# A mixing pipeline in which the second mixing stands one group later, with copies and loads placed anew

## The edit

In step g TensorE now issues the row filters of g, the second mixing of g-3 and the first mixing of g-1; ScalarE and VectorE follow that order. GpSimd makes one copy to TL a step (eight steps from group 3) instead of two in each of four. The RP products are made at groups 4, 7, 10 and 12, and `rows_low` waits for each as it is used, no longer for all at the start. The shift sums go ahead of the row filters on TensorE, and the small column work ahead of `z_lo` on VectorE. ScalarE and VectorE drain bank 0 of the next image before their loop turns over. The first two chunks of the image after are loaded one store earlier.

```diff
--- before.py
+++ after.py
@@ -230,6 +230,7 @@
         Y_BANKS, Y_FIRST = ((4, 7), (5, 6)), 3
         Z_BANKS, Z_SECOND = 0, 6
         SPLIT = NE // 2
+        RP_STEPS, TL_FIRST = (4, 7, 10, 12), 3
         XS_CHUNKS = (NCH - NCH // 2, NCH // 2)
 
         def y_banks(g):
@@ -309,9 +310,9 @@
 
                 store(0)
                 for e in range(1, NE):
-                    if p == 1 and e == NE - 1:
+                    store(e)
+                    if p == 1 and e == NE - 2:
                         first_loads_of(later, nn + 1)
-                    store(e)
                     q = p * SPLIT + (e - 1) // 2
                     if q >= NCH:
                         continue
@@ -494,6 +495,9 @@
                 if e >= 2:
                     pe.wait_ge(S["i_hi"], u * NE + e - 1)
                     pe.wait_ge(S["i_lo"], u * NE + e - 1)
+                if e % (NE // NR) == 0:
+                    pe.wait_ge(S["rp_hi"], u * NR + e // (NE // NR) + 1)
+                    pe.wait_ge(S["rp_lo"], u * NR + e // (NE // NR) + 1)
                 for c in range(EG):
                     a, ch = 224 * (c % 2), e * EG + c
                     for n, (dpart, f) in enumerate(HI_LO):
@@ -552,35 +556,31 @@
             def mixing(u, p, sums, early, between, small_read):
 
                 if p == 0:
+                    sums()
                     pe.wait_ge(S["t_hi"], (u + 1) * NS1)
                     row_step(u, 0, lo_wait=(u + 1) * NS1)
                 row_step(u, 1, banks=Z_SECOND)
-                sums()
                 mix1(u, p, 0, 0, False)
                 row_step(u, 2, 1)
                 mix1(u, p, 1, 1, True)
                 early()
-                mix2(u, p, 0, 0)
-                row_step(u, 3, 3)
-                mix1(u, p, 2, 0, True)
-                mix2(u, p, 1, 1)
-                between()
-
-                def step(g, o, t):
+                for g in range(3, NG):
                     row_step(u, g, g)
-                    mix1(u, p, g - 1, (o + 1) % 2, True)
-                    if g - 2 == Y_FIRST:
+                    if g - 3 == Y_FIRST:
                         small_read()
-                    mix2(u, p, g - 2, o)
-                straight(4, NG, step)
-                mix1(u, p, NG - 1, 1, True)
-
-                pe.wait_ge(S["rp_hi"], (u + 1) * NR)
-                pe.wait_ge(S["rp_lo"], (u + 1) * NR)
+                    mix2(u, p, g - 3, (g - 3) % 2)
+                    if g - 3 == 1:
+                        between()
+                    mix1(u, p, g - 1, (g - 1) % 2, True)
+                mix2(u, p, NG - 3, (NG - 3) % 2)
+                mix1(u, p, NG - 1, (NG - 1) % 2, True)
+
                 pe.wait_ge(S["tl_done"], (u + 1) * NTL)
+                pe.wait_ge(S["z_lo"], (u + 1) * NG)
                 rows_low(u, 0)
                 mix2(u, p, NG - 2, 0)
                 mix2(u, p, NG - 1, 1)
+                pe.wait_ge(S["r_full"], (u + 1) * NG)
                 rows_low(u, 1)
                 pe.wait_ge(S["y_hi"], u * NG + NG - 1)
                 pe.wait_ge(S["y_lo"], u * NG + NG - 1)
@@ -780,17 +780,14 @@
                     biased()
                 r_full(u, p, 0, False)
 
-                def step(g, o, t, banks=None, first=False):
-                    z_hi(u, p, g, o % 2)
+                for g in range(2, NG):
+                    z_hi(u, p, g, g % 2)
+                    if g >= 3:
+                        y_hi(u, g - 3, y_banks(g - 3))
                     r_full(u, p, g - 1)
-                    y_hi(u, g - 2, banks or Y_BANKS[o % 2])
-                    if first:
-                        rp_hi(u, 0)
-                    if o == 2:
-                        rp_hi(u, t + 1)
-                for o in range(4):
-                    step(2 + o, o, 0, y_banks(o), o == 0)
-                pairs(2, NG, step, unroll=4, skip=1)
+                    if g - 1 in RP_STEPS:
+                        rp_hi(u, RP_STEPS.index(g - 1))
+                y_hi(u, NG - 3, y_banks(NG - 3))
                 r_full(u, p, NG - 1)
                 y_hi(u, NG - 2, y_banks(NG - 2))
                 y_hi(u, NG - 1, y_banks(NG - 1))
@@ -827,8 +824,8 @@
                 if q == 1:
                     expo(0)
             act.wait_ge(S["consts_in"], 16 * len(late_loads))
+            conv(0, 0, 0, False)
             with act.Fori(0, B) as b:
-                conv(b, 0, 0, False)
                 conv(b, 1, 1, False)
                 pairs(2, NCONV - 2, lambda kk, o, t: conv(b, kk, o, True))
                 conv(b, NCONV - 2, 0, True)
@@ -841,6 +838,7 @@
                 inverse(u0, 0, b + 1, lambda: None)
                 mixing(u1, 1, None)
                 inverse(u1, 1, b + 1, lambda: expo(b + 1))
+                conv(b + 1, 0, 0, False)
 
 
         @block.vector
@@ -1057,25 +1055,23 @@
             def mixing(u, p, scales, between):
 
 
+                scales[0]()
                 if p == 0:
                     z_lo(u, p, 0, 0)
                 z_lo(u, p, 1, 1, Z_SECOND)
-                scales[0]()
                 r_hi(u, 0, 0, False)
-                def step(g, o, t, banks=None, reuse=True):
-                    z_lo(u, p, g, o % 2)
-                    if not reuse:
+                for g in range(2, NG):
+                    z_lo(u, p, g, g % 2)
+                    if g >= 3:
+                        y_lo(u, g - 3, y_banks(g - 3))
+                    r_hi(u, g - 1, (g - 1) % 2, g > 2)
+                    if g == 2:
                         scales[1]()
-                        rp_full(u, p, 0, False)
-                    r_hi(u, g - 1, (o + 1) % 2, reuse)
-                    y_lo(u, g - 2, banks or Y_BANKS[o % 2])
-                    if o == 1:
-                        rp_full(u, p, t + 1)
-                for o in range(4):
-                    step(2 + o, o, 0, y_banks(o), o > 0)
-                    if o == 1:
+                    if g == 4:
                         between()
-                pairs(2, NG, step, unroll=4, skip=1)
+                    if g in RP_STEPS:
+                        rp_full(u, p, RP_STEPS.index(g), g > RP_STEPS[0])
+                y_lo(u, NG - 3, y_banks(NG - 3))
                 r_hi(u, NG - 1, 1)
                 dve.wait_ge(S["r_hi"], (u + 1) * NG)
                 tt(bands(1, 1), rt[:, :, :, :], bands(1, 0), ALU.subtract).then_inc(S["r_lo"], 1)
@@ -1151,12 +1147,14 @@
                 v.bn_stats(bst[:, g, :], x0[:, g * (CK // 2):(g + 1) * (CK // 2)]).then_inc(S["bst_done"], 1)
             dve.wait_ge(S["stats_in"], 16 * len(stat_loads))
             setup_attention(chain("a_chain", A_LINKS, 0))
+            conv(0, 0, 0)
             with dve.Fori(0, B) as b:
                 u0, u1, nn = b * UNITS, b * UNITS + 1, b + 1
                 v.tensor_scalar(m0d[:], k["diag"][0:C, :], GM[0:C, :], None, ALU.mult).then_inc(S["m0_diag"], 1)
 
                 def bank(kk, o, t):
-                    conv(b, kk, o % 2)
+                    if kk:
+                        conv(b, kk, o % 2)
                     measure(nn, kk, o // 2, o % 2, t + 1)
                 pairs(0, NCONV - 2, bank, unroll=4)
                 conv(b, NCONV - 2, 0)
@@ -1201,6 +1199,7 @@
                 for _ in steps[0]:
                     pass
                 link.last()
+                conv(nn, 0, 0)
 
 
         @block.gpsimd
@@ -1241,15 +1240,19 @@
                 v.tensor_tensor(RP[:, 1, o, :].rearrange("p g h -> p (g h)"), lt[:].rearrange("p g h -> p (g h)"),
                                 RP[:, 0, o, :].rearrange("p g h -> p (g h)"), ALU.subtract).then_inc(S["rp_lo"], 1)
 
-            def low_copy(u, n):
+            def low_part(u, n, part):
 
                 pool.wait_ge(S["t_lo"], u * NS1 + (n + 1) * (TLC // 2))
                 pool.nop(nofuse=True)
                 cs = slice(n * TLC, n * TLC + TLC)
-                for part in range(2):
-                    ins = v.tensor_copy(TL[:, part, cs, :].rearrange("p c (v q) -> p c v q", q=2),
-                                        T[:, part, 0, :, cs, :].rearrange("p v c q -> p c v q"))
-                ins.then_inc(S["tl_done"], 1)
+                ins = v.tensor_copy(TL[:, part, cs, :].rearrange("p c (v q) -> p c v q", q=2),
+                                    T[:, part, 0, :, cs, :].rearrange("p v c q -> p c v q"))
+                if part:
+                    ins.then_inc(S["tl_done"], 1)
+
+            def low_copy(u, n):
+                low_part(u, n, 0)
+                low_part(u, n, 1)
 
             def ring_chunk(nn, q):
                 ring_lo(nn, q, q % 2, xc[:, (q + 1) % 2, :])
@@ -1264,18 +1267,14 @@
             def mixing(u, p, after):
                 r_lo(u, 0, 0)
 
-                def step(g, o, t, first=False):
-                    r_lo(u, g - 1, (o + 1) % 2)
-                    if first:
-                        rp_lo(u, 0)
-                    if o == 2:
-                        rp_lo(u, t + 1)
-                for o in range(4):
-                    step(2 + o, o, 0, o == 0)
```

(12 more changed lines are left out.)

## The computation

```python
x = x + _L0_conv_ref(_gn(x), conv_w, att_w1, att_w2)
x = x + _L1_conv_ref(_gn(x), w1, w2, b1, b2)
# _L1_conv_ref
yl, yh = _dtcwt_fwd(x)                    # filters along W, then H
r1 = relu(mult(xr, w1[0]) - mult(xi, w1[1]) + b1[0])   # first mixing
i1 = relu(mult(xr, w1[1]) + mult(xi, w1[0]) + b1[1])
r2 = mult(r1, w2[0]) - mult(i1, w2[1]) + b2[0]         # second mixing
i2 = mult(r1, w2[1]) + mult(i1, w2[0]) + b2[1]
return _dtcwt_inv(yl, yh2)
```

## The kernel as it stood

| what | before |
|---|---|
| time, median of 3 | 3763.84 us (3762.21 to 3767.58) |
| profiled execution, own time | 3767.89 us |
| its span | 3766.1 us |
| mean granted TensorE clock | 0.986 |
| PE busy | 3462.6 us, 92% |
| DVE busy | 2649.3 us, 70% |
| ACT busy | 2044.6 us, 54% |
| POOL busy | 1569.9 us, 42% |
| R low on POOL (L1231), mean of one | 1461 ns |
| R high on DVE (L1022), mean of one | 551 ns |
| one of the two ACTIVATEs of `r_full` (L741), mean | 538 ns |

### One profiled run, no edit

One profiled execution on the slowest core, in us unless ns is written; L12 is line 12 of the kernel. 1 busy time (PEld: TensorE's weight loads), 2 busy tenths in 40 slices (PEclk: granted clock), 3 DMA queues, 4 the chain that ended last, 5 costly groups with the idle time before them and its releaser, 6 DMA issues.

```text
span 3766.1 us, 142835 instructions
## 1 busy us (share of the span) xinstructions
PE 3462.6 (92%) x59253; PEld 3035.1 (81%) x59253; DVE 2649.3 (70%) x4421; ACT 2044.6 (54%) x3740; POOL 1569.9 (42%) x1420
## 2 busy tenths in 40 slices
PE   3999998989999999999999999999898999999998
PEld 3788887878878789787888878888788887878877
DVE  4776767767677676777767677676776767767676
ACT  2564646546365563655636556464664646546365
POOL 3443434344343443435435344343434434344343
PEclk9999999999999999999999999999999999999999
DMA  6033231322314123231332303323042231422314
GB/s 140 22 93 76 69 89 28 95 60 69 96 33 95 47 69 100 50 90 31 78 91 66 79 26 88 81 69 83 22 97 70 69 90 30 97 54 69 96 41 98
DMA packets 330612, 267.83 MB, mean 71 GB/s; under 512 B 266080, under 2 KB 297712, under 8 KB 329968
## 3 DMA queue, kind: packets, MB, share of 16 engines
q1 hardware_dynamic: 329968, 258.61, 28.1%
HBM read 123.54 MB, written 51.38 MB: 46 GB/s over the span
## 4 chain that ended last, share of the span: by engine, by line
issue 32%; PE 31%; POOL 22%; SPq 7%; DVE 3%; ACT 2%; DMA 1%; POOLq 1%; DVEq 0%; ACTq 0%
POOL R L1231 13%; PE PS L395 10%; PE PS L401 7%; POOL TL L1250 5%; PE PS L514 4%; POOL RP L1241 4%; SPq L293 3%; SPq L285 3%; PE PS L537 3%; PE PS L500 2%; PE PS L509 1%; DMA xc<-in_x 1%; SPq L307 1%; ACT zr L741 1%; DVE R L851 1%
## 5 line engine op out<-in xcount | busy, mean ns | idle before, releaser
L1231 POOL TENSOR_TENSOR R<-zr,R 128x672 f16<-128x672 f32 x416 | 607.7, 1461 | 646.9 <-DVE R L1022 646.9
L741 ACT ACTIVATE zr<-PS,b1s 128x448 f32<-128x448 f32 (+1 forms) x896 | 435.9, 538 | 269.8 <-POOL R L1231 213.7
L395 PE MATMUL PS<-w,xs 128*128 128x192 f16 (+2 forms) x6750 | 500.6, 234 | 65.7 <-DVE bank_sum L1004 47.6
L1235 POOL TENSOR_TENSOR xring<-xc,xring 128x896 f16<-128x896 f32 x112 | 205.8, 1837 | 802.4 <-ACT xring L773 802.4
L395 PEld LDWEIGHTS PS<-w,xs 128*128 128x128 f16 x6750 | 481.9, 100 | 71.8 <-DVE bank_sum L1004 51.6
L1015 DVE SCALAR_TENSOR_TENSOR zr<-PS,scol,zr 128x672 f16<-128x672 f32 x448 | 408.3, 914 | 161.7 <-ACT zr L733 160.6
L453 PE MATMUL PS<-zr,m1w 64*128 64x336 f16 x5376 | 473.1, 308 | 19.7 <-ACT zr L741 17.8
L477 PEld LDWEIGHTS PS<-m2w,R 128*128 128x128 f16 x5376 | 308.0, 99 | 199.0 <-issue 107.1
L477 PE MATMUL PS<-m2w,R 128*128 128x128 f16 x5376 | 401.3, 222 | 70.7 <-POOL R L1231 38.0
L851 DVE TENSOR_TENSOR Y<-PS,Y 128x512 f16<-128x512 f32 (+1 forms) x896 | 456.3, 550 | 9.8 <-ACT Y L749 9.8
L716 ACT CAST x<-PS 112x512 f16<-112x512 f32 x224 | 131.4, 586 | 602.2 <-PE PS L401 602.2
(11 more groups left out here) (133 smaller groups left out, 7848.1 us busy)
## 6 DMA issues: line engine op xcount, KB each, us to landing
xc<-in_x SPq DMA_DIRECT2D x452, 224.0 KB, 3.6
xs<-xring SPq DMA_DIRECT2D x476, 114.0 KB, 3.3
out<-O SPq DMA_DIRECT2D x256, 196.0 KB, 2.6
xp<-xring SPq DMA_DIRECT2D x476, 57.0 KB, 2.5
zr<-in_cw SPq DMA_DIRECT2D x17, 864.0 KB, 4.5
Y<-in_x SPq DMA_DIRECT2D x14, 224.0 KB, 5.5
cw_last<-in_cw SPq DMA_DIRECT2D x1, 288.0 KB, 3.0
xc<-in_m1raw SPq DMA_DIRECT2D x1, 256.0 KB, 2.8
```

Of the source, the lines that this page charges most:

```text
L395: mm(PS[:, 6 + slot, lo * C:(hi + 1) * C], xsw[:, bass.ds((kk * ROWS + row) * WP + dx, LW)], w16[:, w0:w0 + (hi - lo + 1) * C], start=(row ...
L741: ins = nc.scalar.activation(rt[:, :, :, :].rearrange("p (j q) b i -> p q j (b i)", j=JG)[:, :, :, c0:c1], PS[:, 2:4, 0:JG * RW].rearrange ...
L1231: v.tensor_tensor(bands(slot, 1), rt[:, :, :, :], bands(slot, 0), ALU.subtract).then_inc(S["r_lo"], 1)
```

## On the chip

New time over old: 0.9933, so faster.

The changed kernel takes 3740.41 us (median of 4 runs, 3736.56 to 3744.31); the kernel before, in the same comparison, 3765.71 us. The ratio is 0.9933, 95% interval 0.9916 to 0.9951: 25.3 us faster, where 93 us were forecast.

The account below looks back on a forecast made before the run. TensorE was taken to bound the kernel, with only its idle time to be won. The terms 3.5 + 0.7 + 0.4 + 1.2 = 5.8 us an image, 93 us in 16, gave 3671 us, range 3630 to 3730.

Parts of the forecast that it names:

- the chain through rt, R high and R low: Mixing stage: this chain is nearly as long as its step, a settled step repeating after 3.12 us.
- Spread TL copies: Start of unit 0: GpSimd's work beside R low falls from 3.31 to 2.4 us a step; 3.5 us an image back.
- One row filter more of time for R low: Mixing: the later second mixing gives R low more time; 0.7 us at unit 1's start, part of unit 0's 3.5.
- moved but not fewer: RP products in mixing: they still delay the low part of zr; no term in the sum.
- the long step: Start of unit 0, the worst stretch: four steps took 18.20 us where settled ones take 12.48, 5.7 us lost.
- Bank 0 drained early: Convolution: sums drained before VectorE's and ScalarE's loop turns over; 1.2 us an image of TensorE's wait won.
- Shift sums ahead: TensorE, ahead of the row filters: taking the shift sums first fills a wait there, 0.4 us an image.
- The slower case: Mixing: RP product plus TL copy overrun the step, R chain slips; 3 us an image net, 3812 us; slower 0.08.

## Review

### Why the forecast was four times too large

**The measured outcome.** The kernel became 25.3 us faster (3765.7 to 3740.4 us). Two parts of the change win, and a third gives most of it back. With the spread TL copies (one a step on GpSimd, no longer two), the early drain of bank 0 and the other small moves, but mixing in the old order, the kernel takes 3683.9 us, 82 us less than before. The new order of mixing (second mixing three groups behind, ahead of the first) with the RP products at their new places costs 56.5 us of that. This is the main cause of the small gain. What the smaller parts, such as the later waits of `rows_low`, do alone wasn't run.

**What bounds the kernel.** The forecast said TensorE, with only its idle time to be won, and that held. It also said that the chain through rt, R high and R low is nearly as long as a step (from the first mixing of one group to that of the next). That held too: without RP products late steps take 3.15 us in both orders, in the new one against settled steps of 3.01 us.

**Spread TL copies: 3.5 us an image forecast, 2.4 measured.** On the kernel before they alone won 34.7 us (3767.0 to 3732.3): the first five whole steps of unit 0, up to 6.02 us before, fell to 4.4 us and less. The reason given, that the pairs of copies and R low together overran GpSimd's step, is borne out: TensorE's wait for R low fell from 38.0 to 24.2 us with the copies spread, and its longest wait for the low part of zr from 1.66 to 1.3 us. The forecast even took the pairs as shorter than they are there, 1.85 us, where the four pairs at the start of unit 0 took 2.16, 2.25, 2.17 and 1.86 us. The clock, which fell in mixing in 11 of 16 images before and in none with the copies spread, has a small share: within one trace, the first image left out, the images without a fall took 46.53 us in unit 0 before, and all images 44.29 us with the copies spread, so 2.24 of the 2.43 us are no clock. Of the forecast size two thirds came.

**One row filter more of time for R low: the failed step.** The forecast took the later second mixing as a pure gain, 0.7 us in unit 1 and part of unit 0's. Of the RP products, "moved but not fewer", it said that they still delay the low part of zr, and put the price of their new places at nothing. TensorE's wait for R low did go, 38.0 us, but the wait for the low part of zr rose by 74.3 us. Unit 1 lost 0.61 us (40.82 to 41.43) where 0.7 was to be won. Without RP products in both kernels unit 1 takes 39.96 us in either order, so the order itself neither wins nor loses there; the RP products cost 0.86 us in the old places and 1.47 us in the new ones. The trace shows how. In the new VectorE order the RP product stands right behind R high, the very operation that releases R low on GpSimd. Here is one such step of the changed kernel, all engines:

```profile
1300.34 0.51 DVE L1020 CAST R<-zr 128x672 f16<-128x672 f32 x1 [0.58 <-ACT zr L741]
...
1300.76 0.62 DVE L849 TENSOR_TENSOR lt<-k_lowf,gst 112x448 f32<-112x448 f32 x1
...
1300.93 1.77 POOL L1230 TENSOR_TENSOR R<-zr,R 128x672 f16<-128x672 f32 x1 [0.78 <-DVE R L1020]
...
1302.79 0.97 ACT L741 ACTIVATE zr<-PS,b1s 128x448 f32<-128x448 f32 x2 [1.03 <-POOL R L1230]
...
1303.66 0.56 ACT L757 CAST RP<-lt 112x448 f16<-112x448 f32 x1
...
1304.11 0.83 ACT L733 ACTIVATE zr<-PS,scol 128x672 f16<-128x672 f32 x1
...
1304.98 0.92 DVE L1013 SCALAR_TENSOR_TENSOR zr<-PS,scol,zr 128x672 f16<-128x672 f32 x1 [0.67 <-ACT zr L733]
...
1305.95 0.22 PE L435 MATMUL PS<-k_rowf,T 112*128 112x112 f16 x1 [0.60 <-DVE zr L1013]
```

The product (lt) began 0.17 us ahead of R low, and R low took 1.77 us instead of 1.46. ScalarE's r_full, which waits for it, began late, the RP cast followed ahead of the next zr, and the row filters waited 0.60 us. R low was longer beside 112 of the 128 RP products in the changed kernel. Those products began 0.2 us ahead of it or at the same moment (within 0.05 us). In the kernel before all 128 products ran beside R low too, but each began 0.1 to 1.2 us behind it; there R low kept its 1461 ns and the product took longer, 1.14 us in the mean where it is 0.67 in the changed kernel. The changed kernel's group of R low:

```profile
L1230 POOL TENSOR_TENSOR R<-zr,R 128x672 f16<-128x672 f32 x416 | 645.8, 1553 | 659.7 <-DVE R L1020 659.7
```

Without RP products no R low took over 1.48 us. An estimate from the step shown: R low's stretch is 0.31 us, and the cast puts the next high part of zr from 1303.66 to 1304.11, 0.45 us; together 0.76 us, about the 0.68 us by which such a step (3.69 us) is longer than a settled one (3.01). No run took the two apart.

**The pile at the start of unit 0.** The forecast looked at the long step and blamed the TL copies. The copies had their part, but it did not see that the four operations of the variance and an RP product stand together on VectorE ahead of the low part of zr. The change keeps them together, at group 4: the step is 6.26 us (6.02 before) and TensorE's wait 2.34 us (1.66), and the clock fell at it in 12 images. Moving the first two RP products one group later, with all else as changed, won 29.0 us (3740.4 to 3711.5 us), about half of the 56.5 us, and the clock no longer fell there. The long step shrank by 0.94 us even against images without a fall, 15 us in all; the falls had cost 0.76 us each (unit 0 took 46.64 us with a fall and 45.88 without), 9 us in 12 images.

**Bank 0 drained early: 1.2 us an image forecast, 2.1 measured.** The wait for the sums fell by 24.2 us (47.6 to 23.4), 1.5 us an image. The stretch from bank 1 to the column filters became 2.05 us shorter. TensorE's idle time in it fell by 1.64 us an image (3.23 to 1.59), and its time at half clock from 1.59 to 1.00 us, worth up to 0.30 us more. Draining bank 0 in the loop again cost 17.2 us, less than 16 x 2.1, since unit 0 then took 0.63 us an image less: the clock fell in mixing in 6 images in place of 12, and the first step was 0.34 us shorter. The early loads alone win nothing: with them in and bank 0 back in the loop, the stretch was 47.92 us (47.83 before).

**Shift sums ahead: 0.4 us forecast, under 0.2 measured.** From the column filters to the first mixing it takes 14.19 us before and 14.15 after. The wait of the row filters for T fell from 10.0 to 3.9 us, the forecast's 0.4 us an image, but the sums now take their own time ahead of it. The next step gained 0.1 us (3.09 to 2.97). With bank 0 drained in the loop again it gained 0.46 us (2.63); in the changed kernel a 0.26 us idle of VectorE before the first low part of zr, whose cause stays open, stands against that.

**The slower case.** The danger named there, VectorE and GpSimd overrun where an RP product falls in, is what happened, half a microsecond at a time, with the early parts won as well. It was given a chance of 0.08 and no place in the sum.

### What to carry to other kernels

When an engine's order is changed, look not only at whether the reordered operations gain slack but at what the side work now stands next to: here an RP product of 0.6 to 1.1 us, placed behind the operation that starts the critical chain on GpSimd, gave back, with the new order, 0.9 to 2.7 us a unit. Keep side jobs out of each other's step: one constant, moving an RP product away from the variance, was worth 29 us. And don't price a fall of the clock by the mean clock: compare stretches with a fall and without one in the same trace. Here the mean would have made it worth up to 26 of 29 us, and the images without a fall leave it 9.

### What the runs showed of the hardware

**The clock falls at a short idle, and the fall costs less than the mean clock says.** TensorE, over 90% busy, waited 1.66 us (before) or 2.34 us (changed) at one place in each image, and its granted clock fell to half there in 11 and 12 of 16 images. Where the longest wait at that place was 0.36 to 1.40 us (TL spread, RP later, old order, without RP), it never fell there. That the length of this one wait decides isn't shown: in the kernel before, another wait of 0.62 us stands 2.5 us ahead of it, and with the copies spread that one is gone too. The Trainium skill, "TensorE: Matmul & The Clock Gate", section "What's actually happening", gives two levels, 1.2 and 2.4 GHz, set by how busy TensorE has been; the traces agree on the levels, with only 1.00 and 0.50 in the clock's records. A fall made unit 0 longer by 0.29 us (before), 0.67 us (bank 0 back in the loop) and 0.76 us (changed), while TensorE's idle time there became 0.8 to 1.7 us less. Draining bank 0 in the loop again brought 10 falls around the convolution in place of 3, and 6 in mixing in place of 12.

**VectorE and GpSimd stretch each other.** A VectorE operation on one column took 1.45 us when R low ran on GpSimd, 0.71 to 0.75 us beside a TL copy, and 0.22 us with GpSimd idle; two others behind it, with one input each, took 0.15 beside a TL copy. An RP product took 0.60 to 1.88 us, R high 0.49 to 1.19, and R low 1.45 to 1.97. Here the one that began first kept its time: an RP product that began 0.1 us or more behind R low ended 0.48 us after R low's end, in all 128 cases of the kernel before, and R low kept its 1.46 us; one that began ahead of R low took 0.62 us, and R low 1.77. The low part of zr, which reads one operand from PSUM, took 0.89 to 0.92 us whatever GpSimd did. The Trainium skill, "GPSIMD Engine Reference", section "Specifications", says that GpSimd's SBUF interface is shared with VectorE, with contention for VectorE instructions that have two SBUF inputs or run in a 2-port mode. The traces agree: the RP product and the one-column operation have two SBUF inputs and are stretched, the low part of zr has one and is not. R high has one as well and was stretched, though only beside TL copies; whether it runs in a 2-port mode no trace here shows.
